# A post-layer-norm transformer stack: two of four variance products from squares split in two parts, another bank, new orders, fill products

### What does this kernel compute?

```python
def _layernorm(x, scale, bias):
    m = jnp.mean(x, axis=-1, keepdims=True)
    v = jnp.mean(jnp.square(x - m), axis=-1, keepdims=True)
    return (x - m) * jax.lax.rsqrt(v + EPS_LN) * scale + bias

def _block(x, p):
    ...
    Q = jax.nn.elu(q) + 1.0
    K = jax.nn.elu(k) + 1.0
    KV = jnp.einsum('nsh,nsh->nh', K, v)
    Ksum = jnp.sum(K, axis=1)
    Z = 1.0 / (Q * Ksum[:, None, :] + EPS_Z)
    V = Q * KV[:, None, :] * Z
    attn = jax.nn.gelu(jnp.einsum('nla,ad->nld', V, Wo) + bo)
    x = _layernorm(attn + residual, ln1_s, ln1_b)
    residual = x
    h = jax.nn.gelu(jnp.einsum('nld,df->nlf', x, Wf1) + bf1)
    ff = jax.nn.gelu(jnp.einsum('nlf,fd->nld', h, Wf2) + bf2)
    x = _layernorm(ff + residual, ln2_s, ln2_b)
    return (x, None)
```

### Which lines change?

Two of the four variances of a step (first norm, half 0, and second norm, half 1) are now made from squares in two fp32r parts: a high part (ACT squares a second time for the one, DVE casts for the other), a low part (a DVE subtraction for each), and two fp32r passes against an fp32r matrix of 1/128. The squares go to the tile y instead of a tile of their own. The attention output of half 0 goes to the bank Cb, not Oa. The orders of ACT, PE and DVE in a step are new. In the first two steps PE issues 15, 14 and 14 products of 384 columns into SV, which nobody reads.

```diff
...
+        mean_r = sb("mean_r", [P, P], F32R)
...
+        WO_BANK = (CB[1], O[1])
...
             def square(which, u, h):
                 act.wait_ge(centre_mm[which], upto(u, h))
-                after(act, var_mm[which], upto(u - 1, h))
-                nc.scalar.activation(sq[:, half(2 * which + h)], CENTRED[which][h][:, :],
+                nc.scalar.activation(y[which][:, half(h)], CENTRED[which][h][:, :],
                                      ACT.Square).then_inc(sq_done[which], 1)
+            def high_square(which, u, h):
+                assert which == h == 0
+                after(act, var_mm[0], upto(u - 1, 0))
+                nc.scalar.activation(sq_h[:, half(0)], CENTRED[0][0][:, :], ACT.Square).then_inc(sqh_done[0], 1)
...
             def gelu_attend(u, h):
                 act.wait_ge(wo_mm, upto(u, h))
-                after(act, yl_done[0], upto(u - 1, h))
-                nc.scalar.activation(y[0][:, half(h)], O[h][:, :], GELU,
+                if h == 0:
+                    after(act, sql_done[0], u)
+                else:
+                    after(act, var_mm[0], upto(u - 1, 1))
+                nc.scalar.activation(y[0][:, half(h)], WO_BANK[h][:, :], GELU,
                                      bias=param(u // 4, BO)).then_inc(gelu_done[0], 1)
...
                 act.wait_ge(wf2_mm, upto(u, h))
-                after(act, yl_done[1], upto(u - 1, h))
+                if h == 1:
+                    after(act, sql_done[1], u)
+                else:
+                    after(act, var_mm[1], upto(u - 1, 0))
                 nc.scalar.activation(y[1][:, half(h)], O[h][:, :], GELU,
                                      bias=param(u // 4, BF2)).then_inc(gelu_done[1], 1)
...
                     gelu_feed(s - 2, 1)
                 if feeds:
                     gelu_hidden(s - 1, 1)
+                    gelu_hidden(s - 1, 2)
+                    gelu_hidden(s - 1, 3)
                 if attends:
                     gelu_attend(s, 0)
-                if feeds:
-                    gelu_hidden(s - 1, 2)
-                if attends:
                     gelu_attend(s, 1)
                 if feeds:
-                    gelu_hidden(s - 1, 3)
                     gelu_hidden(s - 1, 4)
                     gelu_hidden(s - 1, 5)
+                    gelu_hidden(s - 1, 6)
                 if ends:
                     square(1, s - 2, 1)
-                if feeds:
-                    gelu_hidden(s - 1, 6)
                 if attends:
                     square(0, s, 0)
-                if feeds:
-                    gelu_feed(s - 1, 0)
+                    high_square(0, s, 0)
+                if feeds:
+                    gelu_hidden(s - 1, 7)
                 if attends:
                     square(0, s, 1)
                 if feeds:
-                    gelu_hidden(s - 1, 7)
+                    gelu_feed(s - 1, 0)
...
+            def fill(n, w):
+                for _ in range(n):
+                    nc.tensor.matmul(SV[:, 0:QKV], cen[:, :], w[:, 0:QKV], start=True, stop=True)
...
                 pe.wait_ge(V_done, upto(s, h))
                 if s == 0:
                     pe.wait_ge(wfirst_loaded, 16)
-                if h == 0 and s > 0:
-                    pe.wait_ge(hid_done, hid_upto(s - 1, 0))
-                elif h == 0:
-                    pe.wait_ge(reluq_done, upto(p, 0))
+                if h == 0:
+                    after(pe, norm_done[0], upto(s - 1, 1))
                 elif s > 1:
                     pe.wait_ge(gelu_done[1], upto(s - 2, 1))
                 elif s == 1:
                     pe.wait_ge(gelu_done[0], upto(0, 1))
-                nc.tensor.matmul(O[h][:, :], raw(s // 4, WO, P), V[:, half(h)], start=True,
+                nc.tensor.matmul(WO_BANK[h][:, :], raw(s // 4, WO, P), V[:, half(h)], start=True,
                                  stop=True).then_inc(wo_mm, 1)
...
             def feed_out(u, m):
                 h, j = m // FB, m % FB
-                if j == 0 and u + 1 < UNITS:
-                    pe.wait_ge(gelu_done[0], upto(u + 1, h))
+                if j == 0 and h == 1 and u + 1 < UNITS:
+                    pe.wait_ge(gelu_done[0], upto(u + 1, 1))
                 elif j == 0 and h == 1:
                     pe.wait_ge(gelu_done[1], upto(u - 1, 1))
                 pe.wait_ge(hid_done, hid_upto(u, m))
...
                 if h == 0:
                     after(pe, *newer(which, u, 0, norm_done))
                 elif which == 0:
-                    after(pe, norm_done[0], upto(u - 1, 1))
+                    pe.wait_ge(gelu_done[0], upto(u, 0))
...
             def variance(which, u, h):
-                pe.wait_ge(sq_done[which], upto(u, h))
+                split = which == h
+                if split:
+                    pe.wait_ge(sql_done[which], u + 1)
+                else:
+                    pe.wait_ge(sq_done[which], upto(u, h))
                 if h == 1:
                     pe.wait_ge(ln_done[which], upto(u, 0))
                 elif which == 0:
                     after(pe, ln_done[1], upto(u - 2, 1))
                 else:
                     after(pe, *newer(1, u, 1, ln_done))
-                nc.tensor.matmul(SV[:, :], mean_all[:, :], sq[:, half(2 * which + h)], start=True,
-                                 stop=True).then_inc(var_mm[which], 1)
+                if split:
+                    nc.tensor.matmul(SV[:, :], mean_r[:, :], sq_h[:, half(which)], start=True, stop=False)
+                    mm = nc.tensor.matmul(SV[:, :], mean_r[:, :], sq_l[:, half(which)], start=False, stop=True)
+                else:
+                    mm = nc.tensor.matmul(SV[:, :], mean_all[:, :], y[which][:, half(h)], start=True, stop=True)
+                mm.then_inc(var_mm[which], 1)
...
                 if p is not None:
                     project(s, p, 1, "K")
                 if ends:
+                    feed_out(s - 2, 6)
                     centre(1, s - 2, 0)
+                if s == 0:
+                    fill(15, wqkv_h[0])
                 if p is not None:
                     project(s, p, 1, "Q")
                     project(s, p, 1, "V")
                     prepare_gram(s)
                 if ends:
                     variance(1, s - 2, 0)
-                    feed_out(s - 2, 6)
                     feed_out(s - 2, 7)
+                if s == 1:
+                    pe.wait_ge(ln_done[0], upto(0, 1))
+                    pe.wait_ge(wf_set, 1)
+                    fill(14, wf1_h[0])
                 if feeds:
                     hidden(s - 1, 0, p)
                     hidden(s - 1, 1, p)
                 if s == UNITS + 2:
                     turn_z(0, 0)
                     turn_x(0, 0)
+                if s == 0:
+                    fill(14, wqkv_h[0])
                 if attends:
                     attend_out(s, 0, p)
+                if feeds:
+                    feed_out(s - 1, 0)
+                if attends:
                     attend_out(s, 1, p)
                 if feeds:
-                    feed_out(s - 1, 0)
                     hidden(s - 1, 4, p)
                     feed_out(s - 1, 1)
                     hidden(s - 1, 5, p)
+                    hidden(s - 1, 6, p)
                 if ends:
                     centre(1, s - 2, 1)
                 if feeds:
-                    hidden(s - 1, 6, p)
+                    hidden(s - 1, 7, p)
+                if attends:
+                    centre(0, s, 0)
+                if feeds:
                     feed_out(s - 1, 2)
                 if attends:
-                    centre(0, s, 0)
+                    centre(0, s, 1)
                 if feeds:
                     feed_out(s - 1, 3)
-                if attends:
-                    centre(0, s, 1)
-                if feeds:
-                    hidden(s - 1, 7, p)
                 if ends:
                     variance(1, s - 2, 1)
...
+            def high_square(which, u, h):
+                assert which == h == 1
+                dve.wait_ge(sq_done[1], upto(u, 1))
+                after(dve, var_mm[1], upto(u - 1, 1))
+                nc.vector.tensor_copy(sq_h[:, half(1)], y[1][:, half(1)]).then_inc(sqh_done[1], 1)
+            def low_square(which, u, h):
+                dve.wait_ge(sq_done[which], upto(u, h))
+                dve.wait_ge(sqh_done[which], u + 1)
+                nc.vector.tensor_tensor(sq_l[:, half(which)], y[which][:, half(h)], sq_h[:, half(which)].bitcast(F32),
+                                        ALU.subtract).then_inc(sql_done[which], 1)
...
                 if p is not None:
                     k_by_v(p, 0)
                     min_k(p, 1)
+                if feeds:
+                    high(0, s - 1, 0)
+                if p is not None:
                     make_k(p, 1)
                     k_by_v(p, 1)
                 if p is not None and p % 2 == 1:
                     sums(p)
                 if feeds:
-                    high(0, s - 1, 0)
```

(84 more changed lines are left out.)

### Where does the old version spend its time?

The page is one execution under the profiler, slowest core; times in us unless marked ns, Lnnn a source line. Parts: engine busy times, 40 slices in busy tenths (PEclk is TensorE's granted clock), DMA queues, the critical chain, the costliest instruction groups (busy, mean ns, idle before and its releaser), DMA issues. The chain is left out here.

```text
span 1084.0 us, 13210 instructions
## 1 busy us (share of the span) xinstructions
PE 978.2 (90%) x3578; PEld 611.6 (56%) x3578; DVE 846.6 (78%) x2215; ACT 826.2 (76%) x1304; POOL 113.9 (11%) x111
## 2 busy tenths in 40 slices
PE   5689999999999999999999999999989659999993
PEld 3345555555555556555555555555555348778772
DVE  6658888888888888888888888888866447778873
ACT  4679988898998999899888989898888523544352
POOL 3200000000000000000000010101100011332322
PEclk9799999999999999999999999999999859999997
DMA  8000000000000000000020000000002000000000
GB/s 317 1 0 1 1 0 1 1 1 0 1 1 1 1 1 1 1 0 1 1 83 1 0 1 1 1 0 1 1 1 78 1 0 1 11 11 11 11 20 19
DMA packets 8182, 15.84 MB, mean 15 GB/s; under 512 B 944, under 2 KB 5424, under 8 KB 7984
## 3 DMA queue, kind: packets, MB, share of 16 engines
q1 hardware_dynamic: 7680, 14.82, 3.8%
q10 hardware_dynamic: 432, 0.20, 0.1%
HBM read 12.92 MB, written 2.10 MB: 14 GB/s over the span
## 5 line engine op out<-in xcount | busy, mean ns | idle before, releaser
L462 ACT ACTIVATE hid<-R,par 128x512 f32<-128x512 f32 x224 | 154.1, 689 | 33.8 <-PE R L660 33.6
L1084 DVE SCALAR_TENSOR_TENSOR y<-x,par,y 128x512 f32<-128x512 f32 x120 | 89.6, 747 | 68.4 <-ACT y L468 66.5
L789 PE MATMUL SV<-sq,mean_all 128*128 128x512 f32 x256 | 132.8, 600 | 4.9 <-ACT sq L440 2.9
L759 PE MATMUL Oa<-hid,wraw 128*128 128x512 f32 x256 | 133.8, 604 | 0.0
L759 PE MATMUL Ob<-hid,wraw 128*128 128x512 f32 x256 | 125.4, 592 | 0.0
L658 PE MATMUL R<-xr_h,wqkv_h 128*128 128x512 f32 x160 | 91.0, 569 | 24.9 <-DVE cen L1455 10.9
L658 PE MATMUL R<-x_h,wf_h 128*128 128x512 f32 x224 | 110.8, 495 | 0.0
L446 ACT ACTIVATE rs<-SV,eps_ln 128x512 f32<-128x512 f32 x128 | 88.8, 693 | 13.4 <-PE SV L789 12.9
L1095 DVE TENSOR_TENSOR y_l<-y,y_h 128x512 fp32r<-128x512 f32 x128 | 88.7, 693 | 1.3
L659 PE MATMUL R<-x_l,wf_h 128*128 128x512 f32 x224 | 88.4, 395 | 0.0
L660 PE MATMUL R<-x_h,wf_l 128*128 128x512 f32 x224 | 88.3, 394 | 0.0
(11 more groups left out here) (203 smaller groups left out, 2313.6 us busy)
## 6 DMA issues: line engine op xcount, KB each, us to landing
wraw<-w_dram SPq DMA_DIRECT2D x7, 768.0 KB, 12.1
x<-x_dram SPq DMA_DIRECT2D x8, 256.0 KB, 6.3
Q<-x_dram SPq DMA_DIRECT2D x1, 2048.0 KB, 8.4
out_dram<-sq SPq DMA_DIRECT2D x8, 256.0 KB, 2.3
wraw<-w_dram SPq DMA_DIRECT2D x2, 512.0 KB, 4.6
wraw<-w_dram SPq DMA_DIRECT2D x1, 576.0 KB, 6.8
wraw<-row_dram SPq DMA_DIRECT2D x1, 512.0 KB, 6.7
wraw<-bias_dram SPq DMA_DIRECT2D x1, 512.0 KB, 5.9
```

What stands on the lines that cost most here:

```text
L462: nc.scalar.activation(hid[:, m * CH:(m + 1) * CH], HIDDEN[m][:, :], GELU, bias=param(u // 4, BF1 + m % FB)).then_inc(hid_done, 1)
L759: mm = nc.tensor.matmul(O[h][:, :], raw(u // 4, WF2 + j * P, P), hid[:, m * CH:(m + 1) * CH], start=(j == 0), stop=(j == FB - 1))
L789: nc.tensor.matmul(SV[:, :], mean_all[:, :], sq[:, half(2 * which + h)], start=True, stop=True).then_inc(var_mm[which], 1)
L1084: nc.vector.scalar_tensor_tensor(out=g, in0=t, scalar=b, in1=g, op0=ALU.add, op1=ALU.add).then_inc(y_done[which], 1)
```

### How fast was the old version?

| what | value |
|---|---|
| median of 3 runs | 1086.17 us (1085.89 to 1086.31) |
| the profiled execution's own time | 1085.79 us |
| its span | 1084.0 us |
| busy in the span: PE, DVE, ACT | 978.2, 846.6, 826.2 us |
| mean granted clock of PE | 0.969 of full speed |
| start of ACT's first table load of a step, three steps in a row | 546.00, 571.51, 596.85 us |
| PE waits at the head of the step at 548.06 us | 1.09 us, released by DVE's xr_l |
| ACT square (L440), DVE cast (L1091), DVE subtraction to a low part (L1095), mean of one in two steps | 602, 455, 684 ns |

### What was expected?

The prediction took PE to bound the steady stretch, with DVE and ACT close behind. It summed 1086 - 21 (steps) - 3 (fills) = 1062 us, taken as 1063, range 1045 to 1086; faster had chance 0.80.

### What happened to the run time?

Change in run time: -1.8%.

The changed kernel takes 1066.55 us (1066.15 to 1067.76) against 1086.03 us, a ratio of 0.9824 with an interval of 0.9807 to 0.9841: 19.5 us less.

The account below looks back on a forecast made before the run.

Parts of the forecast that it names:

- PE bounds the steady stretch, so the 0.8 us a step that the split saves on it come back: PE in the steady stretch: two variances made as fp32r passes save 2 x (0.86 - 0.46) = 0.8 us a step.
- Nobody has much room, but DVE and ACT stay under the step's 25.4 us with what is added: Per step: ACT gains 0.6 us, DVE 1.8 us; busy then PE 23.7, ACT 23.3, DVE 23.4 us, each under 25.4.
- The new order takes away part of the wait for xr_l: Step's head: making xr_l ahead of the sum waiting for ACT's GELU should remove part of a 1.09 us wait.
- The new bank frees the first attention product from a hidden GELU: First attention product on PE: the new bank ends its dependence on a hidden GELU; no size given.
- The fills bring 3 us through the clock: First two steps, granted clock 0.75: fill products turn half-clock passes into full ones, put at 3 us.
- The way to the other side: DVE becomes the bound, 1114 us: DVE's 1.8 us enter the chain to the next projections, only PE's 0.8 returns: +1.0 us a step; slower had chance 0.14.
- 0.7 us a step: Steady steps: expected net saving per step, over some 31 steps counted as 21 us.

### Why the time came out as predicted although its largest term was wrong

The main cause of the 19.5 us is two tied orders that the change undid. With only the attention output of half 0 put in the bank Cb, the kernel took 1073.1 us (12.8 us less). With that and one DVE instruction (which makes xr_l, the low part of the next projection's input) put ahead of a sum that waits for ACT's last GELU, it took 1064.9 us (8.2 us less again). All orders and the fills together, with fp32 variances, took 1061.5 us. The split then costs 5.0 us and brings the change to 1066.6 us: 12.8 + 8.2 + 3.4 - 5.0 = 19.4 us. The parts were added in this one order; the bank was not taken out of the changed kernel.

The points of the prediction:

- **PE bounds the steady stretch, so the 0.8 us a step that the split saves on it come back.** This step failed. The saving is real: a pass costs 0.23 us and an fp32 product 0.86, so the work of a step falls from 50 x 0.23 + 14 x 0.86 = 23.5 us to 54 x 0.23 + 12 x 0.86 = 22.7 us. But the split alone in the kernel before took 1086.3 us, ratio 1.0009: in 692 us PE was busy 15 us less, and its wait at the step's head for DVE's xr_l grew from 8.7 to 22.1 us. The bound was read from PE's busy time, 24.5 us a step. In four regular steps of 25.2 us each that leaves 0.7 us free, but the work is only 23.5 us, so 1.7 us were free: records of passes overlap, and one behind an fp32 product begins inside it. The Trainium skill warns in "Perfetto Trace Analysis", section "Identifying the Most-Contended Engine", that matmul busy time is not a good measure of how close a kernel is to its limit, as pipelined matmuls look smaller in the trace. The warning holds here, but the error is to the other side: 24.5 us busy hold 23.5 us of work.
- **Nobody has much room, but DVE and ACT stay under the step's 25.4 us with what is added.** True by busy time, and not enough where it mattered. Once in four steps GpSimd splits the first feed-forward weights of a coming layer, and in the changed kernel, beside it, a DVE cast took 0.88 instead of 0.44 us and a subtraction 1.75 instead of 0.68 us. The old order had this fall on xr_l (1.75 us, and PE's wait of 1.1 us at the head). In the changed kernel the squares' cast and the subtraction ahead of the last centring of the step meet it: PE waits 1.37 us there, and the step takes 26.16 us where the fp32 form takes 24.9. With GpSimd's work cut to one column the changed kernel took 1058.7 us, 7.9 us less, and the step 24.7 us. In the other steps the split does gain, about 0.25 us each (23.8 against 24.1, 24.6 against 24.9), a third of the forecast 0.8; what takes the rest was not isolated. Four steps together lose 0.4 us by the split, 3 of the 5.0 us over 28 steps, and the other 2 us fall outside these regular steps.
- **The new order takes away part of the wait for xr_l.** Right, but it had no price of its own, and the 1.1 us at the head, read in one step, do not stand in every step: PE stood there 9 times in 692 us, 8.7 us in all. Put beside the bank, the move is worth 8.2 us: GpSimd's work then slows an instruction that nobody waits for (Q, 1.77 us) and not xr_l. Beside the new orders of ACT and PE it is worth 24.6 us; without it they run to 1092.3 us.
- **The new bank frees the first attention product from a hidden GELU.** Right as a mechanism, but it had no term in the sum. It measured 12.8 us, the largest single gain. The trace of before had shown its two waits: 11.4 us of PE for the hidden GELU in 14 steps, and 20.9 us of weight loads for the attention GELU in 28.
- **The fills bring 3 us through the clock.** The clock from 27 to 54 us went from 0.75 to 0.94, 0.81 without the fills. Without them the kernel took 1068.8 us, 2.3 us more, but the two intervals overlap and the trace shows 0.6 us by the fourth step. The size is not settled. The start's other 4.7 us come from orders: the changed kernel begins its step number 3 at 87.4 us, the one with only the bank and the move at 93.0 us. Which order does it was not isolated.
- **The way to the other side: DVE becomes the bound, 1114 us.** It did not, but the long step once in four, where PE waits for DVE, is the same thing in small.

So 0.7 us a step was forecast and 0.6 measured (100.8 to 98.4 us for four steps), from other sources than named. That the time came out near the forecast is luck: a saving of 0.8 us a step that did not come back on its own stood in the sum, and a bank's 12.8 us did not. The sum has a slip too, without weight: 31 steps of 0.7 us are 21.7 us, not 21.

### What carries over to other kernels?

Before counting saved matrix time as saved time, add up the work from the distances between ends and compare it with the step: the difference is waiting, and a saving without a wait removed only lengthens a wait. Look at instructions that are ready and stand in their engine's queue behind one that waits for another engine (here 2.5 us), and at buffers shared by two stages: moving one instruction and changing one bank gave 1064.9 us, as good as the whole change with its 1066.6 us (their intervals overlap). When GpSimd works only now and then, see which DVE instructions fall beside it, and whether anyone waits for them.

### What did the runs show of the hardware?

GpSimd's cast and subtraction of 128x512 (0.61 and 1.32 us) slowed the DVE instructions that ran beside them: in the changed kernel a cast from 0.44 to 0.88 us and a subtraction of two SBUF operands from 0.68 to 1.75 us, in the kernel before the one that makes xr_l from 0.74 to 1.75 us. The prediction had no term for it. The Trainium skill says in "SBUF — State Buffer", section "Who interferes with whom", that a DVE instruction with two SBUF inputs contends with a GpSimd instruction that reads SBUF, that the port pair they share is an exclusive lock, and that the order of issue decides which of the two blocks. The trace agrees: the subtraction starts at 231.66 us, 0.12 us behind GpSimd's, ends 0.55 us behind its end at 232.86, and took 0.68 us with GpSimd's work cut to one column.
